# The seam between two halves of a kernel: x of two batches normalised, turned and gated in the first half's last batches

### What does this kernel compute?

```python
# first half
x = x + tanh(g_xattn[0]) * xattn(ctx, ctx, layernorm(x), mask, wq, bq, wk, bk, wv, bv, wo, bo)
# second half: its input is layernorm of the new x
x = x + tanh(g_ffn[0]) * ffn(layernorm(x), Wq, Wk, Wv, Ws, Wd, Wo)

def ffn(x, Wq, Wk, Wv, Ws, Wd, Wo):
    q = einsum('btc,hdc->bhtd', x, Wq);  k = einsum('btc,hdc->bhtd', x, Wk)
    w, sel = top_k(einsum('btc,hec->bthe', x, Ws), 2)
    mix_v = einsum('bthk,bthke->bthe', sigmoid(w), one_hot(sel, 8))
    v = einsum('bthe,bted->bhtd', mix_v, einsum('btc,edc->bted', x, Wv))
    attn = einsum('bhij,bhjd->bihd', softmax(scale * q @ k.T), v)
    _, sel_o = top_k(einsum('btc,hec->bthe', x, Wd), 2)
    mask_o = one_hot(sel_o, 8).sum(axis=3)
    return einsum('bthe,bthd,efd->bthf', mask_o, attn, Wo).sum(axis=2)
```

### Which lines change?

The tiles and semaphores of the opening steps move into a class `Opening`, made before both halves. In body of batch 30 of `cross` x of batch 0, in body of batch 31 x of batch 1 is normalised and turned; in batch 30 the gates of batch 0 are made too, and DVE finds its two best experts behind the last batch's scores, ahead of the last `normalise`. `k_rest` of the first half becomes the same tile as `k32`. The second half begins with what is left, in a new order: the gates of batch 1, queries, the projections, and `mix_values(0)` before the second keys.

```diff
+class Opening:   # tiles, semaphores, and these, which were functions of switch:
+    def moments_of(self, dve, xb, b):                 # bn_stats, bn_aggr
+    def inverse_deviation(self, pool, b):             # add eps, pow -0.5
+    def normalise_x(self, dve, xb, b):                # (x - mean) * rstd
+    def find_first(self, dve, b):
+        dve.wait_ge(self.gates_copied, b + 1)
+        self.find_best(dve, b, 0, self.gates, 0)      # 5 dependent steps
+        dve.scalar_tensor_tensor(self.rest[:, :, :], self.one_hot[:, 0, :, :], LEAST, self.gates[:, :, :], ALU.mult, ALU.add).then_inc(self.top_step, 1)
+        dve.wait_ge(self.top_step, self.TOP_STEPS * b + self.TOP_FIRST)
+    def find_second(self, dve, b):
+        self.find_best(dve, b, 1, self.rest, 6)       # 5 more
...
 def cross(nc, z, d, c):
-        k32, k_rest = sb("k32", [P, EC, S2]), sb("k_rest", [P, EC, S2])
+        k32 = sb("k32", [P, EC, S2])
+        k_rest = k32
...
 # PE
+            def open_x(e):
+                if e == 0:
+                    pe.wait_ge(v_copied, 2 * (B - 1) + 1)
+                else:
+                    pe.wait_ge(heads_done, B - 1)
+                pe.wait_ge(o.xn_done, e + 1)
+                for t in range(EC):
+                    last = nc.tensor.transpose(bank_ab[:, 0, t * S:(t + 1) * S], o.xn[:, t * P:(t + 1) * P], c.ident[0:S, 0:S])
+                last.then_inc(o.xt_ready, 1)
+
+            def open_gates(e):
+                pe.wait_ge(o.xt_copied, e + 1)
+                for t in range(EC):
+                    last = nc.tensor.matmul(bank_ab[0:S, 0, 0:2 * z.H2 * z.X], o.xnT[:, t, e, :], c.wgT[:, t, :], start=(t == 0), stop=(t == EC - 1))
+                last.then_inc(o.gates_ready, 1)
...
                 weigh(b, p, 0, first)
+                if last:
+                    pe.wait_ge(o.gates_copied, 1)
...
                     turn_x(b + 2)
+                else:
+                    open_x(b + 2 - B)
                 S_(14, 15)
...
                     queries(b + 2)
+                elif front:
+                    open_gates(b + 2 - B)
                 weigh(b, p, 2, False)
...
             weigh(B - 1, 1, NG - 1, False)
+            pe.wait_ge(o.xt_copied, 2)
             heads_back(B - 1)
...
 # ACT, behind exps(b, 2)
+                else:
+                    e = b + 2 - B
+                    act.wait_ge(o.xt_ready, e + 1)
+                    act.activation(o.xnT[:, :, e, :], bank_ab[:, 0, 0:EC * S].rearrange("p (e s) -> p e s", e=EC), ACT.Copy).then_inc(o.xt_copied, 1)
+                    if e == 0:
+                        act.wait_ge(o.gates_ready, 1)
+                        act.activation(o.gates[:, :, :].rearrange("s g e -> s (g e)"), bank_ab[0:S, 0, 0:2 * z.H2 * z.X], ACT.Copy).then_inc(o.gates_copied, 1)
...
 # DVE: moments ahead of score_max(0, 1), x behind score_max(6)
+                else:
+                    o.moments_of(dve, c.X[0:S, b + 2 - B, :], b + 2 - B)
...
+                else:
+                    o.normalise_x(dve, c.X[0:S, b + 2 - B, :], b + 2 - B)
...
             batches(dve, body)
+            dve.wait_ge(o.consts_done, 2)
+            o.find_first(dve, 0)
+            o.find_second(dve, 0)
             normalise(B - 1, False)
             residual(B - 1)
...
 # POOL, between shift(b, 0) and shift(b, 1)
+                else:
+                    o.inverse_deviation(pool, b + 2 - B)
...
 def switch(nc, z, d, c):
 # PE
-            turn_x(0)
-            make_gates(0)
-            pe.wait_ge(gates_copied, 1)
-            turn_x(1)
+            make_gates(1)
             queries((0, 0), 0)
-            make_gates(1)
-            queries((0, 0), 1)
             pe.wait_ge(gates_copied, 2)
             make_proj(0)
-            queries((0, 0), 2)
+            queries((0, 0), 1)
             pe.wait_ge(proj_copied, 1)
             make_proj(1)
-            queries((0, 0), 3)
+            queries((0, 0), 2)
             pe.wait_ge(proj_copied, 2)
             turn_x(2)
+            queries((0, 0), 3)
+            make_gates(2)
             keys((0, 0), 0)
-            make_gates(2)
+            mix_values(0)
             keys((0, 0), 1)
             pe.wait_ge(gates_copied, 3)
             turn_x(3)
             scores(0, 0)
-            mix_values(0)
             keys((0, 0), 2)
             keys((0, 0), 3)
...
 # DVE
-            for b in range(2):
-                moments_of(b)
-                normalise_x(b)
             dve.memset(mv[:, :, :, D:W], 1.0).then_inc(ones_set, 1)
-            select_first(0)
-            select_second(0)
-            moments_of(2)
+            o.moments_of(dve, c.X[0:S, 2, :], 2)
+            add_picks(0)
             weigh_experts(0)
-            normalise_x(2)
-            moments_of(3)
             select_first(1)
-            normalise_x(3)
+            o.normalise_x(dve, c.X[0:S, 2, :], 2)
             select_second(1)
+            o.moments_of(dve, c.X[0:S, 3, :], 3)
             weigh_experts(1)
+            select_first(2)
+            o.normalise_x(dve, c.X[0:S, 3, :], 3)
             shift(0, 0)
             shift(0, 1)
-            select_first(2)
...
```

More of the change, by code:

```diff
@@ L169, in _, with __init__, find_best, step @@
             last.then_inc(bias_turned, 1)
+class Opening:
+    TOP_STEPS, TOP_FIRST, TOP_BEST = 13, 6, 7
+    def __init__(self, nc, z, ctx):
+        S, X, H = z.S, z.X, z.H2
+        sb = lambda name, shape: ctx.enter_context(nc.sbuf_tensor(name, shape, F32))
+        sem = lambda name: ctx.enter_context(nc.semaphore(name))
+        self.minus_half, self.rank_w = sb("minus_half2", [S, 1]), sb("rank_w", [S, X])
+        self.stats, self.moments = sb("stats2", [S, 6]), sb("moments2", [S, 2])
+        self.var_eps, self.rstd = sb("var_eps2", [S, 1]), sb("rstd2", [S, 1])
+        self.xn, self.xnT = sb("xn2", [S, z.E]), sb("xnT2", [P, z.EC, 4, S])
+        self.gates, self.rest = sb("gates", [S, 2 * H, X]), sb("rest", [S, 2 * H, X])
+        self.best, self.first_tie = sb("best", [S, 2, 2 * H]), sb("first_tie", [S, 2 * H])
+        self.tie, self.one_hot = sb("tie", [S, 2 * H, X]), sb("one_hot", [S, 2, 2 * H, X])
+        self.consts_done = sem("consts_done")
+        self.stats_done, self.moments_done, self.eps_added, self.rstd_done, self.xn_done = (
+            sem(n) for n in ("stats2_done", "moments2_done", "eps2_added", "rstd2_done", "xn2_done"))
+        self.xt_ready, self.xt_copied = sem("xt2_ready"), sem("xt2_copied")
+        self.gates_ready, self.gates_copied, self.top_step = sem("gates_ready"), sem("gates_copied"), sem("top_step")
+        self.size = [S, 2 * H, X]
+    def moments_of(self, dve, xb, b):
+        dve.bn_stats(self.stats[:, :], xb).then_inc(self.stats_done, 1)
+        dve.wait_ge(self.stats_done, b + 1)
+        dve.bn_aggr(self.moments[:, :], self.stats[:, :]).then_inc(self.moments_done, 1)
+    def inverse_deviation(self, pool, b):
+        pool.wait_ge(self.moments_done, b + 1)
+        pool.tensor_scalar(self.var_eps[:, :], self.moments[:, 1:2], LN_EPS, None, ALU.add).then_inc(self.eps_added, 1)
+        pool.wait_ge(self.eps_added, b + 1)
+        pool.tensor_tensor(self.rstd[:, :], self.var_eps[:, :], self.minus_half[:, :], ALU.pow).then_inc(self.rstd_done, 1)
+    def normalise_x(self, dve, xb, b):
+        dve.wait_ge(self.rstd_done, b + 1)
+        if b > 0:
+            dve.wait_ge(self.xt_ready, b)
+        dve.tensor_scalar(self.xn[:, :], xb, self.moments[:, 0:1], self.rstd[:, 0:1], ALU.subtract, ALU.mult).then_inc(self.xn_done, 1)
+    def find_best(self, dve, b, r, src, n):
+        def step(n, ins):
+            ins.then_inc(self.top_step, 1)
+            dve.wait_ge(self.top_step, self.TOP_STEPS * b + n)
+        best, tie, first_tie, one_hot = self.best, self.tie, self.first_tie, self.one_hot
+        step(n + 1, dve.tensor_reduce(best[:, r, :], src[:, :, :], AXX, ALU.max))
+        step(n + 2, dve.tensor_tensor(tie[:, :, :], src[:, :, :], best[:, r, :].unsqueeze(2).to_broadcast(self.size), ALU.is_ge))
+        step(n + 3, dve.tensor_tensor(tie[:, :, :], tie[:, :, :], self.rank_w[:, :].unsqueeze(1).to_broadcast(self.size), ALU.mult))
+        step(n + 4, dve.tensor_reduce(first_tie[:, :], tie[:, :, :], AXX, ALU.max))
+        step(n + 5, dve.tensor_tensor(one_hot[:, r, :, :], tie[:, :, :], first_tie[:, :].unsqueeze(2).to_broadcast(self.size), ALU.is_ge))
+    def find_first(self, dve, b):
[5 more added lines that the diff above has]
+        self.find_best(dve, b, 1, self.rest, 6)
@@ L197, in cross @@
     VW = 32
+    o = c.o
     with ExitStack() as ctx:
@@ L725, in copy_weights @@
                     dve.tensor_copy(turns[n][2], turn_banks[n % 3][:, :]).then_inc(wt_copied[1], 1)
+            for e in range(z.X):
+                last_rank = dve.memset(o.rank_w[:, e:e + 1], float(z.X - e))
+            last_rank.then_inc(o.consts_done, 1)
             moments_of(0)
@@ L788, in _ @@
             pool.memset(shifted[:, :, :, S2:SK], LEAST)
```

(49 more changed lines are left out.)

### What did one profiled run look like?

The page is one execution under the profiler, slowest core; times in us unless marked ns, Lnnn a source line. Parts: engine busy times, 40 slices in busy tenths (PEclk is TensorE's granted clock), DMA queues, the critical chain, the costliest instruction groups (busy, mean ns, idle before and its releaser), DMA issues. The chain is left out here.

```text
span 1310.8 us, 40356 instructions
## 1 busy us (share of the span) xinstructions
PE 1250.7 (95%) x15928; PEld 1019.3 (78%) x15928; DVE 865.4 (66%) x2455; ACT 611.9 (47%) x1353; POOL 550.0 (42%) x823
## 2 busy tenths in 40 slices
PE   5799999999999999999978999999999999999996
PEld 4577777777787787777656888888888888888885
DVE  2566766766766676676656677667767666776651
ACT  3456556556555655555423443344344344433431
POOL 3476676666666667667510221222122122212111
PEclk9999999999999999999989999999999999999996
DMA  8898897787778778777305666565656656665663
GB/s 230 189 201 187 190 204 167 168 177 165 161 174 174 161 166 181 155 167 166 78 19 114 147 139 153 133 142 139 158 138 141 142 146 144 131 157 133 142 146 83
DMA packets 262976, 200.21 MB, mean 153 GB/s; under 512 B 195907, under 2 KB 243845, under 8 KB 258693
## 3 DMA queue, kind: packets, MB, share of 16 engines
q1 hardware_dynamic: 262788, 197.64, 65.8%
HBM read 125.49 MB, written 72.11 MB: 151 GB/s over the span
## 5 line engine op out<-in xcount | busy, mean ns | idle before, releaser
L753 POOL TENSOR_SCALAR shifted<-raw,neg_max 112x375 f32<-112x375 f32 x512 | 303.6, 601 | 194.0 <-DVE neg_max L646 127.9
L646 DVE CUSTOM_DVE_ANT_0 raw<-bank_s,maskb 112x375 f32<-112x375 f32 x512 | 269.0, 545 | 115.9 <-issue 76.2
L565 ACT ACTIVATE probsT<-bank_t 128x448 f32<-128x448 f32 x384 | 181.0, 547 | 162.0 <-PE bank_t L382 162.0
L382 PE MATMUL bank_t<-ident,shifted 112*128 112x112 f32 x1536 | 170.4, 260 | 3.0 <-POOL shifted L753 3.0
L382 PEld LDWEIGHTS bank_t<-ident,shifted 112*128 112x128 f32 x1536 | 155.7, 141 | 22.0 <-POOL shifted L753 19.2
L373 PE MATMUL bank_s<-K_stack,Q_stack 128*112 128x375 bf16 x512 | 157.8, 335 | 11.8 <-DVE neg_max L646 7.9
L1316 DVE TENSOR_REDUCE max<-bank_s 112x4 f32<-112x448 f32 x128 | 78.8, 616 | 75.8 <-PE bank_s L1043 75.8
L1403 POOL TENSOR_TENSOR mix_bd<-pm_te,tok 128x448 f32<-128x448 f32 x32 | 30.5, 953 | 209.1 <-DMA pm_te<-pm_dram 209.1
L995 PE MATMUL bank_ab<-xnT,wq2T 128*128 128x224 f32 x512 | 110.6, 359 | 0.4 <-ACT xnT L1159 0.4
L995 PE MATMUL bank_ab<-xnT,wk2T 128*128 128x224 f32 x512 | 109.6, 357 | 1.1 <-ACT kT L1188 0.6
L1392 POOL TENSOR_SCALAR var_eps<-moments 112x1 f32<-112x1 f32 x32 | 7.1, 222 | 233.8 <-DVE moments L1265 233.8
(11 more groups left out here) (135 smaller groups left out, 2205.3 us busy)
## 6 DMA issues: line engine op xcount, KB each, us to landing
K_stack<-k_dram SPq DMA_DIRECT2D x64, 562.5 KB, 7.4
k_dram<-k_parts SPq DMA_DIRECT2D x32, 562.5 KB, 4.9
att_dram<-att_q SPq DMA_DIRECT2D x32, 511.0 KB, 4.1
att_th<-att_dram SPq DMA_DIRECT2D x32, 511.0 KB, 4.3
v_dram<-mv SPq DMA_DIRECT2D x32, 455.0 KB, 6.1
v<-v_dram SPq DMA_DIRECT2D x32, 455.0 KB, 4.0
K_stack<-k_dram SPq DMA_DIRECT2D x32, 375.0 KB, 9.3
Q_stack<-q_dram SPq DMA_DIRECT2D x64, 168.0 KB, 9.2
```

The lines of the kernel that those rows point to most:

```text
L382: last = nc.tensor.transpose(bank_t[0:KP, k, j * S:(j + 1) * S], shifted[:, g % 2, j, k * KP:(k + 1) * KP], c.ident[0:S, 0:S])
L565: act.activation(probsT[:, g % 2, k, :], bank_t[0:KP, k, 0:G * S], ACT.Exp).then_inc(exp_done, 1)
L646: dve.tensor_tensor_reduce(raw[:, g % 2, j, :], bank_s[h % 2][0:S, 0:S2], c.maskb[:, :], -1.0, -LEAST, ALU.add, ALU.min, neg_max[:, g % 2, ...
L753: pool.tensor_scalar(shifted[:, g % 2, j, 0:S2], raw[:, g % 2, j, :], -1.0, neg_max[:, g % 2, j:j + 1], ALU.mult, ALU.add).then_inc(shift_ ...
```

### How fast was the old version?

| | |
|---|---|
| time, median of 3 | 1313.19 us (1313.13 to 1314.36) |
| the profiled execution, its own time | 1312.56 us |
| its span in the trace | 1310.8 us |
| granted TensorE clock, mean over the span | 0.985 |
| busy over the span: PE / DVE / ACT / POOL | 95% / 66% / 47% / 42% |

### What happened to the run time?

Run time stayed within half a per cent, down by 0.35%.

| | before | after |
|---|---|---|
| time, median of 20 runs of each | 1314.47 us (1310.52 to 1319.81) | 1309.40 us (1303.79 to 1315.21) |
| ratio to before, 95% interval | | 0.9965 (0.9953 to 0.9978) |
| span of the profiled execution | 1310.8 us | 1306.0 us |
| granted clock, mean | 0.985 | 0.986 |

The change made the kernel 0.35% faster, which is 4.6 us of 1314.5 (by the interval 2.9 to 6.2 us).

What follows compares the result with a forecast made beforehand. PE bounds the steady stretches, a chain the seam. 5.2 + 1.0 - 1.5 + 2.0 - 1.5 - 0.5 = 4.7 us gained gives 1308.5 us, range 1305.8 to 1311.2, with 0.80 for faster.

Steps and rivals of the forecast that it cites:

- main cause: Opening of the second half: queries start about 2.1 us after it instead of 7.3, 5.2 us won.
- earlier mixes: Second half: the mix of batches 0 and 1 reaches DRAM earlier; of PE's 3.6 us wait for mix_bd, 2 goes.
- the low clock: After the second half opens: the low clock will fall on useful matmuls; 1.5 us of the gain taken back.
- The gates of batch 1 out of the way: Second half's opening: the gates of batch 1 are gone from between the queries, another 1.0 us won.
- The first half's last batches: Last two batches: four small transposes and one set of gates, about 1.75 us of PE, counted as 1.5 lost.
- the picks, 0.5 us: First half's end: eleven picking steps, about 5 us on DVE, nearly fit its 4.84 us idle time, costing 0.5.
- counter-case: Picks collide with POOL's shifts, low clock and mix_bd stay: 4 us paid, below 3 regained, 1314.5 us; slower 0.03.

### Why was the prediction right?

The forecast was 1308.5 us, 4.7 us faster; the ratio of 0.9965 makes 4.6 us of it (2.9 to 6.2). The direction and the main cause held. That the number is so close is partly luck: half of the gain counted from earlier mixes went to a new wait, the cost of the low clock fell in another place than was said, and a cost of over 2 us was not in the sum at all.

- **The main cause: PE no longer waits for the opening chain.** It was said that the queries would start about 2.1 instead of 7.3 us after the second half opens. In the traces it is 1.82 instead of 7.25 us, 5.4 us won against 5.2 forecast. The gain comes from x being turned and batch 0's gates made: with only the new order of the second half the time stayed where it was (ratio 1.0001, 0.9980 to 1.0021), and with x and the gates early but the picks back in the second half it was 0.9965 (0.9941 to 0.9990), the ratio of the whole change. No run moved x or the gates by itself.
- **The gates of batch 1 out of the way, 1.0 us.** They took 2.02 us at the low clock and are the only work left ahead of the queries. No run measured this term by itself.
- **The low clock, 1.5 us taken back: the size came out, the place did not.** The forecast had it fall on useful matmuls after the opening. Over the 10.2 us at half speed PE was busy for 8.67 instead of 5.72 us, and half of the 2.95 us between is 1.5. But behind the opening it was 5.98 against 5.72 us, a cost of some 0.1 us; the rest fell on the tail of the first half, whose last transposes and projection took 2.69 instead of 1.53 us. The Trainium skill, on the page "TensorE: Matmul & The Clock Gate", section "What's actually happening", says that the gate knows half and full rate and nothing between, and that the number of slow matmuls differs from run to run of one kernel. The traces agree: the last projection of the first half took 1.12 us in one kernel and 2.05 us in another, and the mean granted clock ran from 0.979 to 0.992 over the 20 runs of the changed kernel.
- **The first half's last batches, 1.5 us, and the picks, 0.5 us.** With the traces lined up at the first transposes of batch 30 the batches grew by 1.4 us and the tail by 0.4 us, for the picks ran until 666.12 us and the heads were turned at 665.74. The collision of the picks with POOL's last shifts, which the forecast named as part of its counter-case, is there but small: one picking step (a `tensor_tensor`) took 0.77 us beside a shift where its twin took 0.42. The Trainium skill's page "Trainium Architecture — The Big Picture", section "What this means for kernel authors", says that VectorE and GpSimd share a port pair of SBUF that only one of them holds at a time. The traces fit that: in the kernel with the picks back in the second half, where POOL ran nothing beside it, this same step took 0.42 us.
- **The step that missed: 2 us from earlier mixes.** The sum took it that with the picks of batch 0 made early, `mix_bd` would be there in time. PE's waits for `mix_bd` and `v` did shrink, from 3.6 + 1.4 to 1.3 us, by 3.7. But a new wait of 2.7 us came, for x of batch 3, so that 1.0 was left. It comes from ACT's order: the exponential of batch 1 was placed behind the first copy of keys, DVE waited 8.76 us for it, in order, and x of batch 3 stood behind. With that one exponential moved ahead, and nothing else, PE's wait fell from 2.69 to 0.28 us. The ratio was then 0.9939 (0.9911 to 0.9967), whose interval still overlaps that of the whole change. The picks had a part in the earlier mixes, as the forecast said: with them put back, the waits for `mix_bd` and `v` were 3.3 us instead of 1.3. But the time did not show it.
- **What the sum put at nothing: the rest of the first half.** The four kernels with the changed first half reached batch 30 at 631.4 to 632.9 us, the two with the old one at 629.1. Of these 2.2 to 3.8 us, 1.1 are the same in all four, and the others lie behind a stretch at half speed near 45 us. Which part of the change makes them (the tile that `k_rest` and `k32` now share, or the constants set at the start) is not shown. The forecast had no term for either. The kernel that pays for the early work without using it was 0.39% slower (0.21 to 0.56%), which is 5.2 us; the lag before batch 30 and the 1.8 us behind it make 4.0 to 5.6. Its second half, the old program, also took 2.0 us longer in the trace, and why stays open.
- **The sum as the traces give it.** From the opening to the first output projection of the second half 7.1 us are won, where the forecast had 6.7. The last two batches and the tail cost 1.8, where it had 2.0, and the lag before them 2.2, where it had none. That leaves 3.1 us, within the measured 2.9 to 6.2 but at its low end; another 2 us went to half speed in that trace between batch 30 and the opening. By the times alone the second half would win 4.6 + 5.2 = 9.8 us, each with an interval of some 2 us to either side. So the opening is the cause that the runs show, and the agreement with 4.7 us is not a check of each term.

### What carries over to other kernels?

Where one stage hands over to the next, look for the first heavy instruction of the new stage and for what it truly needs: here x of two batches normalised and turned and one set of gates, a chain of 7.25 us before the first queries, which could run beside work of the old stage. Move that and no more; the eleven picking steps went along and brought nothing that could be measured (a ratio of 0.9965 with them and without), because the engine that they left was waiting anyway. Then walk through each engine's in-order list around the new place: a single copy or exponential behind a late partner holds back everything behind it, and it can show up as a wait for something quite different. And compare the two traces ahead of the place that was changed too: here over 2 us were lost where nothing of the new work had been put.

### What did the runs show of the hardware?

- One program's runs spread over 11.4 us (1303.79 to 1315.21, 20 runs of the changed kernel), and the mean granted clock goes along with it: 0.992 in the fastest, 0.979 in the second slowest. Stretches at half speed came behind thin spots of PE, but not behind the same ones in each trace: PE was busy for 2.70 us of 626 to 630 in the kernel before and in the one with only the new order, whose program is the same up to there, yet the first kept the high clock through 630 to 632 us and the second ran there at 0.50.
- The end of the kernel depends on it too: the same last projection took 1.95 us after the change, at the high clock, and 3.72 us before it, at the low one.
- A `tensor_tensor` of 112x256 on VectorE took 0.77 us beside a `tensor_scalar` of GpSimd and 0.42 us without one; a `tensor_reduce` of the same tile beside the same GpSimd instruction took 0.41 us.
